# A transformer block with ternary weights: chunk-wise turns for the first pair of tiles, and a different split of the ternary rounding among ScalarE, VectorE and GpSimd

**Profile.** How to read it: one execution, slowest core, us unless ns; L and a number is a source line. 1 busy time by engine, 2 the same in 40 slices (tenths; PEclk the granted TensorE clock), 3 DMA queues, 4 the chain that set the end, 5 groups by cost and what they waited for, 6 DMA issues and landing times.

```text
span 229.1 us, 2903 instructions
## 1 busy us (share of the span) xinstructions
PE 204.7 (89%) x870; PEld 93.8 (41%) x870; DVE 181.8 (79%) x374; ACT 140.9 (62%) x178; POOL 113.3 (49%) x156
## 2 busy tenths in 40 slices
PE   8726194889989999999999999999999999999994
PEld 6202063334433444444444444443443444444441
DVE  0499989996999989799878899688896785577521
ACT  2588998796899960469783065847625365367300
POOL 2986848580992997671883636005986000000000
PEclk9995555699999999999999999999999999999999
DMA  6999976398022184212246236411864643440492
GB/s 235 424 424 430 410 238 245 104 382 339 4 48 44 34 177 114 69 23 49 46 81 148 70 56 153 92 46 47 160 76 77 154 92 64 122 92 0 79 199 92
DMA packets 47360, 32.84 MB, mean 143 GB/s; under 512 B 40944, under 2 KB 41072, under 8 KB 45808
## 3 DMA queue, kind: packets, MB, share of 16 engines
q1 hardware_dynamic: 47200, 32.51, 49.6%
q10 hardware_dynamic: 144, 0.13, 0.4%
HBM read 18.48 MB, written 4.19 MB: 99 GB/s over the span
## 4 chain that ended last, share of the span: by engine, by line
PE 62%; DMA 14%; DVE 10%; ACT 6%; issue 3%; SPq 3%; ACTq 0%; DVEq 0%
PE pD L963 21%; PE pG L934 19%; PE pU L947 18%; DMA x<-in_x 10%; DMA stage_b<-stage_b 4%; PE pA L911 3%; SPq L334 2%; DVE st L1220 2%; ACT stage_b L732 2%; ACT hid L725 2%; DVE hid L1324 2%; DVE probs L1236 2%; ACT up_w L677 1%; ACT down_w L672 1%; ACT L725 1%
## 5 line engine op out<-in xcount | busy, mean ns | idle before, releaser
L725 ACT ACTIVATE hid<-pG,act_g 128x512 f32<-128x512 f32 x64 | 43.5, 686 | 56.5 <-PE pG L934 55.8
L934 PE MATMUL pG<-gate_w,xqT 128*128 128x512 f16 x256 | 64.6, 385 | 4.9 <-DVE xqT L1316 3.2
L947 PE MATMUL pU<-up_w,xqT 128*128 128x512 f16 x256 | 63.6, 379 | 0.2 <-DVE hid L1324 0.2
L963 PE MATMUL pD<-down_w,stage_b 128*128 128x512 f16 x256 | 58.5, 379 | 0.7 <-DMA stage_b<-stage_b 0.7
L1324 DVE TENSOR_TENSOR hid<-pU,hid 128x512 f32<-128x512 f32 x64 | 43.4, 682 | 7.3 <-PE pU L947 7.2
L934 PEld LDWEIGHTS pG<-gate_w,xqT 128*128 128x128 f16 x256 | 25.0, 99 | 40.6 <-issue 7.2
L963 PEld LDWEIGHTS pD<-down_w,stage_b 128*128 128x128 f16 x256 | 24.8, 98 | 32.2 <-issue 3.4
L732 ACT ACTIVATE stage_b<-hid,inv 128x1024 f16<-128x1024 f32 x32 | 36.1, 1140 | 2.8 <-DVE inv L1342 2.8
L947 PEld LDWEIGHTS pU<-up_w,xqT 128*128 128x128 f16 x256 | 24.9, 98 | 31.2 <-DVE hid L1324 1.4
L531 POOL TENSOR_SCALAR out_scale<-den,act_e,down_k 128x1 f32<-128x1 f32 x16 | 6.2, 386 | 50.1 <-DVE den L1339 50.1
L458 POOL TENSOR_TENSOR mask_bias<-attn_bias,pad_bias 128x512 bf16<-128x512 bf16 x16 | 19.5, 1220 | 5.8 <-DVE mx L1236 5.6
(11 more groups left out here) (91 smaller groups left out, 239.9 us busy)
## 6 DMA issues: line engine op xcount, KB each, us to landing
stage_a<-in_L_ffn_w_gate SPq DMA_DIRECT2D x4, 1024.0 KB, 10.3
stage_b<-in_L_ffn_w_up SPq DMA_DIRECT2D x4, 1024.0 KB, 18.7
stage_a<-in_L_ffn_w_down SPq DMA_DIRECT2D x4, 1024.0 KB, 4.8
stage_b<-in_x SPq DMA_DIRECT2D x2, 1024.0 KB, 10.0
out<-x SPq DMA_DIRECT2D x8, 256.0 KB, 2.2
out<-stage_b SPq DMA_DIRECT2D x8, 256.0 KB, 2.3
ctx_s<-in_ctx SPq DMA_DIRECT2D x4, 256.0 KB, 9.8
x<-in_x SPq DMA_DIRECT2D x2, 512.0 KB, 7.2
```

The costliest lines, as they stand in the source:

```text
L725: act.activation(hid[:, t % NH, n * 512:(n + 1) * 512], pG[c % NG][:, :], ACT.Silu, scale=act_g[:, t:t + 1]).then_inc(silu_done, 1)
L934: ins = pe.matmul(pG[c % NG][:, :], xqT[:, t // TILES % 2, t % TILES, k, :], gate_w[:, n, k, :], start=k == 0, stop=k == KD - 1)
L947: ins = pe.matmul(pU[c % NU][:, :], xqT[:, t // TILES % 2, t % TILES, k, :], up_w[:, n, k, :], start=k == 0, stop=k == KD - 1)
L963: ins = pe.matmul(pD[t % ND][:, :], hidT[:, t % 2, k, :], down_w[:, k // KD, k % KD, :], start=k == 0, stop=k == KI - 1)
```

**Starting point.**

| what | value |
|---|---|
| time, median of 3 runs | 230.53 us (229.86 to 230.87) |
| profiled execution: time, span | 230.99 us, 229.1 us |
| busy: TensorE | 204.7 us (89% of the span) |
| busy: VectorE | 181.8 us (79%) |
| busy: ScalarE | 140.9 us (62%) |
| busy: GpSimd | 113.3 us (49%) |
| chain that ended last | TensorE 62%, DMA 14%, VectorE 10%, ScalarE 6% |

**Reference program.**

```python
def _quant_weight(w):
    scale = jnp.mean(jnp.abs(w)) + EPS
    wq = jnp.clip(jnp.round(w / scale), -1.0, 1.0)
    return (wq, scale)
def _quant_act(x):
    s = jnp.max(jnp.abs(x), axis=-1, keepdims=True) / 127.0 + EPS
    xq = jnp.clip(jnp.round(x / s), -128.0, 127.0)
    return (xq, s)
def _qlinear(x, w):
    wq, ws = _quant_weight(w)
    xq, xs = _quant_act(x)
    return jnp.einsum('bsi,oi->bso', xq, wq) * xs * ws
# w_gate, w_up: (2048, 512); w_down: (512, 2048)
gate = jax.nn.silu(_qlinear(x, w_gate)); up = _qlinear(x, w_up)
ffn = _qlinear(gate * up, w_down)

# attention of 4 contexts (512 x 128), qc_score = layernorm(x), 512 x 512 scores
scores = jnp.einsum('bsh,bth->bst', qp, kp) * scaling * qc_score
scores = jnp.where(mask, -jnp.inf, scores)
x = x + tanh(g_xattn[0]) * softmax(scores)
x = x + tanh(g_ffn[0]) * ffn(layernorm(x))
```

**Modification.** All twelve weight chunks are now made ternary in one way. The scale is multiplied by 2^24, so that GpSimd's product of weight and inverse scale, written as float16, falls where float16's smallest step is 2^-24 and is rounded to an integer multiple of it; VectorE then bounds the result to -2^-24 to 2^-24. ScalarE's signs and VectorE's own two-step chunks are gone, and the one absolute sum that VectorE did is done by ScalarE. The bias of the exponential and the test for fully masked rows, one VectorE instruction a tile each, become two GpSimd instructions each for a group of two or four tiles. The gate and up products of tiles 0 and 1 are made in turns, chunk by chunk, by a new numbering of the chunks. The eight warming matmuls ahead of the first transposes are gone. The lists of all engines are put in another order, also in the part that is cut here.

```diff
@@ -51,6 +49,11 @@
 def pair(p):
 
     return 2 * p, 2 * p + 2
+
+
+def chunk(t, n):
+
+    return 2 * n + t if t < 2 else NC * t + n
 
 
 def flamingo_block(nc, x, ctxT, masks, params, w_gate, w_up, w_down, out):
...
@@ -296,18 +301,22 @@
 
 
 
-        ABS_BY = ["AAAA", "AVAA", "AAAA"]
-        SIGN_BY = ["VAVA", "VAVA", "AVAA"]
+        ABS_BY = ["AAAA", "AAAA", "AAAA"]
+        SIGN_BY = ["QQQQ", "QQQQ", "QQQQ"]
 
         def wait_ternary(engine, m, n):
-            if SIGN_BY[m][n] == "A":
-                engine.wait_ge(w_ready_act, count(SIGN_BY, "A", m, n))
-            else:
-                engine.wait_ge(w_ready_dve, sum(count(SIGN_BY, who, m, n) for who in "VQX"))
+            engine.wait_ge(w_ready_dve, NC * m + n + 1)
 
         def count(table, who, m, n):
 
             return "".join(table)[:NC * m + n + 1].count(who)
+
+        def chunk_of(m, n):
+            return ternary[m][:, n, :, :].rearrange("p k n -> p (k n)")
+
+        def wait_rounded(engine, m, n):
+            who = SIGN_BY[m][n]
+            engine.wait_ge({"Q": w_round_pool, "X": w_round_act}[who], count(SIGN_BY, who, m, n))
 
         block = stack.enter_context(nc.Block())
...
@@ -467,8 +476,27 @@
                 pool.tensor_tensor(rstd1[:, t0:t1], ve1[:, t0:t1], halves[:, 1:2].broadcast_to([P, t1 - t0]),
                                    ALU.pow).then_inc(rstd1_ready, 1)
 
+            def exp_bias(g):
+                t0, t1 = GROUPS[g]
+                pool.wait_ge(masked, t1)
+                pool.tensor_scalar(nmx[:, t0:t1], mx[:, t0:t1], -1.0, 1.0, ALU.mult, ALU.mult).then_inc(nmx_done, 1)
+                pool.wait_ge(nmx_done, g + 1)
+                pool.wait_ge(rstd1_ready, g + 1)
+                pool.tensor_tensor(negb[:, t0:t1], nmx[:, t0:t1], rstd1[:, t0:t1], ALU.mult).then_inc(negb_ready, 1)
+
+            def valid_sums(g):
+                t0, t1 = GROUPS[g]
+
+                pool.wait_ge(masked, t1)
+                pool.tensor_scalar(valid[:, t0:t1], mx[:, t0:t1], MASKED / 2, 1.0, ALU.is_gt, ALU.mult)\
+                    .then_inc(valid_done, 1)
+                pool.wait_ge(valid_done, g + 1)
+                pool.wait_ge(exp_done, t1)
+                pool.tensor_tensor(ssum[:, t0:t1], valid[:, t0:t1], sums[:, t0:t1], ALU.mult).then_inc(ssum_done, 1)
+
             def residual1(t):
                 probs_t = probs[:, t % TILES, :]
+                pool.wait_ge(tanh_done, 1)
                 pool.wait_ge(rsum_done, group_of(t) + 1)
                 pool.tensor_scalar(probs_t, probs_t, rsum[:, t:t + 1], tanh_g[:, 0:1], ALU.mult, ALU.mult)\
                     .then_inc(gated, 1)
...
@@ -515,14 +543,10 @@
                     .then_inc(act_e_ready, 1)
 
             def weight_round(m, n):
+
                 pool.wait_ge(winv_done, m + 1)
-                pool.tensor_scalar(stages[m][:, n, :], stages[m][:, n, :], winv[:, m:m + 1], ROUND,
-                                   ALU.mult, ALU.add).then_inc(w_round_pool, 1)
...
+                pool.tensor_scalar(chunk_of(m, n), stages[m][:, n, :], winv[:, m:m + 1], 1.0, ALU.mult, ALU.mult)\
+                    .then_inc(w_round_pool, 1)
 
             def scale_out(t):
                 if t == 0:
...
@@ -556,105 +573,120 @@
             mask(1)
             pad_mask_bias(1, 4)
             mask(2)
+            exp_bias(0)
             mask(3)
             rstd(1)
+            valid_sums(0)
             mask(4)
+            exp_bias(1)
             mask(5)
+            std2(0)
+            valid_sums(1)
+            weight_round(0, 0)
             weight_round(0, 1)
-            std2(0)
+            gate_scales(0)
+            weight_round(0, 2)
+            std2(1)
+            centre(2)
             weight_round(0, 3)
-            gate_scales(0)
-            centre(2)
+            centre(3)
+            mask(6)
             up_scales(0)
+            weight_round(1, 0)
+            rstd(2)
             weight_round(1, 1)
-            mask(6)
-            weight_round(1, 3)
-            centre(3)
-            std2(1)
+            mask(7)
             quantise_x(2)
             gate_scales(1)
             quantise_x(3)
             up_scales(1)
-            mask(7)
+            weight_round(1, 2)
+            mask(8)
+            weight_round(1, 3)
+            exp_bias(2)
             weight_round(2, 0)
-            mask(8)
+            mask(9)
+            weight_round(2, 1)
             weight_round(2, 2)
-            rstd(2)
+            valid_sums(2)
+            weight_round(2, 3)
             scale_out(0)
-            weight_round(2, 3)
-            mask(9)
-            rstd(3)
             residual1(4)
...
@@ -671,16 +703,6 @@
                 act.wait_ge(w_loaded[NC * m + n], 16)
                 act.activation(ternary[m][:, n, :, :].rearrange("p k n -> p (k n)"), stages[m][:, n, :], ACT.Abs,
                                accum_out=abs_part[:, m, n:n + 1]).then_inc(abs_act, 1)
-
-            def weight_sign(m, n):
-                act.wait_ge(w_round_pool, count(SIGN_BY, "A", m, n))
-                act.activation(ternary[m][:, n, :, :].rearrange("p k n -> p (k n)"), stages[m][:, n, :], ACT.Sign,
-                               bias=nround_c[:, :]).then_inc(w_ready_act, 1)
...
 
             def q_copy(b):
                 act.wait_ge(q_done, b + 1)
...
@@ -741,56 +763,49 @@
             exp(1)
             weight_abs(0, 2)
             weight_abs(0, 3)
-            q_copy(1)
             exp(2)
             exp(3)
             centre(0)
+            q_copy(1)
+            centre(1)
             weight_abs(1, 0)
-            centre(1)
+            k_copy(1)
+            weight_abs(1, 1)
+            quantise_x(0)
             weight_abs(1, 2)
-            k_copy(1)
-            quantise_x(0)
+            quantise_x(1)
             weight_abs(1, 3)
-            quantise_x(1)
-            act.wait_ge(consts, 3)
-            weight_sign(0, 1)
-            weight_sign(0, 3)
             weight_abs(2, 0)
-            weight_sign(1, 1)
+            weight_abs(2, 1)
             silu(0, 0)
-            weight_sign(1, 3)
+            weight_abs(2, 2)
+            silu(1, 0)
+            weight_abs(2, 3)
             silu(0, 1)
-            weight_abs(2, 1)
+            silu(1, 1)
             silu(0, 2)
-            weight_abs(2, 2)
+            silu(1, 2)
+            q_copy(2)
             silu(0, 3)
-            weight_abs(2, 3)
-            silu(1, 0)
-            silu(1, 1)
-            silu(1, 2)
             silu(1, 3)
-            silu(2, 0)
-            silu(2, 1)
-            weight_sign(2, 0)
-            silu(2, 2)
-            silu(2, 3)
-            weight_sign(2, 2)
-            quantise_hidden(0, 0)
-            q_copy(2)
-            quantise_hidden(0, 1)
+            k_copy(2)
             exp(4)
             exp(5)
             exp(6)
             exp(7)
-            weight_sign(2, 3)
-            k_copy(2)
...
@@ -980,218 +995,216 @@
             weight_sum(0)
             project_k(1)
             score(4)
-            weight_sum(1)
-            pe.wait_ge(xm_act, 1)
-            warm(WARM)
             pe.wait_ge(scored, 5)
             transpose_x(0)
+            weight_sum(1)
             gate(0, 0)
             pe.wait_ge(xqT_ready, 1)
             score(5)
-            gate(0, 1)
-            gate(0, 2)
-            gate(0, 3)
-            up(0, 0)
             gate(1, 0)
-            up(0, 1)
-            up(0, 2)
             pe.wait_ge(scored, 6)
             score(6)
+            gate(0, 1)
+            up(0, 0)
+            up(1, 0)
             gate(1, 1)
+            weight_sum(2)
+            up(0, 1)
+            up(1, 1)
+            pe.wait_ge(scored, 7)
+            score(7)
+            gate(0, 2)
+            gate(1, 2)
+            pe.wait_ge(scored, 8)
+            project_q(2)
+            gate(0, 3)
+            gate(1, 3)
+            project_k(2)
+            up(0, 2)
+            up(1, 2)
+            pe.wait_ge(k_ready, 3)
+            transpose_x(1)
             up(0, 3)
-            gate(1, 2)
-            gate(1, 3)
-            pe.wait_ge(scored, 7)
...
@@ -1236,25 +1249,12 @@
                 dve.tensor_tensor_reduce(probs[:, t % TILES, :], probs[:, t % TILES, :], mask_bias[:, t % 2, :],
                                          1.0, NEG, ALU.add, ALU.max, mx[:, t:t + 1]).then_inc(masked, 1)
 
-            def exp_bias(g):
-                t0, t1 = GROUPS[g]
-                dve.wait_ge(masked, t1)
-                dve.wait_ge(rstd1_ready, g + 1)
-                for t in range(t0, t1):
-                    dve.tensor_scalar(negb[:, t:t + 1], mx[:, t:t + 1], rstd1[:, t:t + 1], -1.0, ALU.mult, ALU.mult)\
-                       .then_inc(negb_ready, 1)
-
             def gate_sums(g):
                 t0, t1 = GROUPS[g]
-                dve.wait_ge(exp_done, t1)
-                dve.wait_ge(tanh_done, 1)
-
-                for t in range(t0, t1):
```

(304 more changed lines are left out.)

420 lines of the change are left out of this document (156 added, 264 removed).

**Outcome.** The edit saved 1.1% of the run time.

The kernel takes 228.03 us (227.88 to 228.35) where the kernel before took 230.70 us: a ratio of 0.9887, 95% interval 0.9867 to 0.9908, or 2.7 us less. The span of the profiled execution goes from 229.1 to 226.1 us.

A forecast was written before the change was run, and what follows sets the result against it. The prediction saw the start as the limit, with VectorE and ScalarE loaded: 3.22 us waiting, 1.9 us low clock and 1.28 us idle make 6.4 us. Winning 5.2 gives 230.5 - 5.2 = 225.3 us, range 221.5 to 229.8.

The forecast's parts named there:

- the turns give the roundings room: GpSimd, 40 to 50 us: the turns ask for one up chunk per four products instead of two; no size given.
- I expect about 5.2 of the 6.4 us to be won: Start of the kernel: of 6.4 us of waiting, low clock and idle time, 5.2 won, 230.5 - 5.2 = 225.3 us.
- The wait of 3.22 us: TensorE waits 3.22 us, before the first gate product at 39.45 us, for transposed tiles that VectorE copies.
- The clock, 1.9 us: From 40 to 45 us TensorE counts as busy at a granted clock of 0.62, which costs 1.9 us.
- The idle time of 1.28 us: From 45 to 50 us TensorE idles 1.28 us, while VectorE is busy 4.83 of 5 us and ScalarE all 5.
- The load sum: ScalarE loses 13.9 us of signs; VectorE loses 13.8, gets at most 10.6; GpSimd gets 14.9 more for roundings, plus softmax steps.
- The order of the later products can win little: From about 50 us TensorE runs almost without a gap, so the gain lies at the start; no size given.
- The strongest way to the other side: GpSimd's list runs two or three roundings late, TensorE starves from 45 to 70 us at low clock: 233 us; slower 0.14.

**Why the gain came, and why it was half of what was forecast.**

The forecast was 5.2 us out of a sum of 6.4 us (3.22 us of waiting ahead of the first gate product, 1.9 us lost to a low clock behind it, 1.28 us of idle time from 45 to 50 us). The sign was right; the time fell by 2.7 us, from 230.70 to 228.03, about half of the forecast, because the change moved the limit to GpSimd.

**The main cause.** The change takes rounding off ScalarE and VectorE and puts it on GpSimd, whose work then decides up to 89 us when TensorE gets what it needs. GpSimd was busy for 9.64 of the 10 us from 40 to 50 us, against 7.26 before, and has 23% of the chain that ended last, against none listed before. Shown: leaving four mask additions of 1.15 us out of GpSimd's list brought the new kernel from 228.0 to 225.3 us, and putting the small softmax steps back on VectorE brought it to 227.1 us. About the amount that was missing, 2.5 us, lay in 4.6 us of GpSimd's work. Part of it is not lateness in the list: 0.85 of the 1.15 us that TensorE waits at 49 us for an up chunk is VectorE's bound held up beside a mask addition, with the rounding already done. No run separates the two.

**Why there is a gain at all.** No part that was tried alone was a gain. In the old lists the new rounding alone made the kernel 8.2 us slower (238.9 us). In the new kernel, undoing the turns of the first pair alone cost 4.4 us (232.4 us): with the turns one up chunk feeds two products in a row, so TensorE has more work per rounding of 2.2 to 2.4 us. The prediction's sentence that the turns give the roundings room is borne out by that time; the waits put down to up chunks hardly differ (1.29 us without the turns, 1.15 with them), so the way in which the turns help is only in part shown. The old rounding in the new lists took 243.0 us, so turns and lists alone were no gain either, as I placed the old steps; a list made for them was not tried.

**The step that failed** is "I expect about 5.2 of the 6.4 us to be won". The prediction named GpSimd as the engine that becomes tight, with 2.7 us idle from 40 to 50 us before, but let the turns answer for that: it put no term for GpSimd's lateness into the sum, gave no working for the 1.2 us that it left, and took the three costs as nearly removed. The runs showed in its place that the three are not a sum, and that GpSimd takes back about half:
- The wait of 3.22 us: the first gate product did come 2.06 us earlier. But such a start had no worth by itself in the old lists: with only the copy ahead of it moved, it came 1.65 us earlier in the old kernel, and the time was 231.0 us, 0.3% above before, because the third gate product then waited 2.23 us for VectorE's chunk.
- The clock, 1.9 us: not won. Read in windows of 1 us, the stretch at half clock behind the first gate product grew from about 4.4 to 5.4 us, since the product came earlier by more than the clock rose earlier. From 40 to 45 us the granted clock was 0.72 where it had been 0.62, between TensorE's two levels of 1.2 GHz (0.5) and 2.4 GHz (1.0), and from 37.4 to 40 us the first products ran at 0.5. Nor was it worth 1.9 us: with more warming 0.91 was granted from 40 to 45 us, and the time fell by 0.2 us, inside the noise, since TensorE only waited longer, 0.95 in place of 0.17 us for a score step of VectorE and 1.51 in place of 1.15 us for the up chunk.
- The idle time of 1.28 us: still 1.24 us, now 1.15 us of it for an up chunk that GpSimd rounds and VectorE bounds; before, it was two gate products that waited for ScalarE (0.79 and 0.49 us).

**The load sum had a miscount.** The prediction counted five roundings on GpSimd before; the trace before holds five of one buffer and two of the other, seven in all. The new ones also take 2.2 to 2.4 us each and not 2.13. GpSimd's rounding went from 15.1 to 27.9 us, 12.8 us more, not far from the 14.9 us of the prediction, but by two errors that partly cancel.

**"The order of the later products can win little"** was too strong. Behind 50 us TensorE's idle time fell from 2.2 to 1.1 us, a third of the gain in the span; the gaps between 130 and 180 us (1.13 us) are gone. This is read from the two traces; no run tried the later lists alone, so whether their order is the cause is not shown.

**The strongest way to the other side**, GpSimd running late and TensorE starving, was the mechanism that did cost the second half of the forecast, at a smaller size than the 233 us given. The fall of 1.1% is clear of the noise, but within 2% it counts as "same", which had a chance of 0.11; the 0.75 for faster was too high. The centre of 225.3 us is, by coincidence, what the kernel takes without the four masks.

**Open:** how much the new places of the other work in the lists are worth by themselves. The rounding alone was 8.2 us slower and the whole change 2.7 us faster, which are 11 us apart; the turns are worth 4.4 of it and the small steps -0.9, which would leave about 7 us for the lists if the parts added up. No run shows that they do, and part of the 7 us may be the plain list that I gave to the rounding alone.

**What to carry to other kernels.**

When work is moved to an engine with a low busy share, count its list in the stretch that matters, since an engine that works through a fixed list can be full there: GpSimd was busy for 49% of the span before and 56% after, but for 9.64 of the 10 us from 40 to 50 us after, and 4.6 us less of its work were worth 2.7 us. Waits that stand side by side in a stretch are not a sum to be won: taking one away (an earlier start, a faster clock) only moved the wait to the next here. If a producer is slow, try an order of the consumer in which each piece feeds more work (4.4 us here), and try the parts of a change one by one: moving the small softmax steps was a loss of 0.9 us inside a gain.

**What the runs showed of the hardware.**

A VectorE instruction grew when a GpSimd instruction began just before it. In the kernel after, three lines of the timeline:

```profile
43.10 0.69 DVE L1355 TENSOR_SCALAR up_w<-up_w 128x2048 f16<-128x2048 f16 x1 [0.30 <-POOL up_w L548]
...
47.31 1.15 POOL L467 TENSOR_TENSOR mask_bias<-attn_bias,pad_bias 128x512 bf16<-128x512 bf16 x1
...
47.47 1.54 DVE L1355 TENSOR_SCALAR up_w<-up_w 128x2048 f16<-128x2048 f16 x1
```

The same bound takes 0.69 us with no mask addition beside it and 1.54 us when one runs from 47.31 to 48.46 us; the 0.85 us are part of TensorE's 1.15 us of waiting behind it. Such time counts as busy in the profile. It goes the other way too: the rounding that began at 54.59 us, with two instructions of VectorE beside it, took 2.94 us, where the shortest took 1.97. The Trainium skill, SBUF — State Buffer, section "Who interferes with whom", states that GpSimd and a VectorE instruction in a two-port mode share a port pair, and that the one that issues second is blocked until the first is done. This trace agrees in the main: the bound ends at 49.01 us, 0.55 us after the mask addition, and another at 60.67 us, which took 1.25 us, also ends 0.55 us after the mask addition beside it; after a full block its whole 0.69 us would have been left.
